# A graph transformer layer on eight cores: the order of loads, half-tile beats, and one weighing piece per pair

### What does this kernel compute?

```python
# layer 0: masked attention with 8 heads of 32
q, k, v = x @ Wq + bq, x @ Wk + bk, x @ Wv + bv          # split into heads
logits = where(adj > 0, q @ k.T / sqrt(32), -1e9)
o = softmax(logits) @ v                                   # per head, put side by side
x = layernorm(x + relu(o @ Wo + bo))
# layer 1: graph attention
h = x @ W.T;  f1 = h @ a1;  f2 = h @ a2
e = where(adj == 0, -1e9, leaky_relu(f1 + f2.T, 0.2))
x = layernorm(x + elu(softmax(e) @ x))
```

### Which lines change?

Every round becomes two beats, and each operation's offset is given in beats, so an operation can stand half a tile earlier or later than before. With it:

- SyncE's queue now loads Wk right behind the two halves of xT, ahead of the first adjacency tile and Wv, and the two broadcast biases (bv, bo) move to it as well. ScalarE's queue keeps Wq, bq and bk.
- The two halves of the weighing, which stood one tile apart (`WEIGH`, `WEIGH + 1`), stand in the same beat: 16 matmuls of 256 columns one behind the other.
- The bias and copy of a projection (`QK_TAKEN`, `FIRST_QK_TAKEN`) no longer has to stand in the round of its matmuls; for batch 1 it stands up to one tile behind them.
- The first half of V of batch 0 is projected in beat 6 (tile 3), ahead of the second unit of scores in beat 8; it stood behind it before (tile 4).
- The closing layer norm has its own lists: `ADD`, `SPREAD2`, `POWER2`, `NORMAL2`. Row tile 5 is normalised (beat 201) before the sum of row tile 7 (beat 202), not after it.

The tiles that VectorE copies out (3 and 7 of each 8) are the same as before.

```diff
-KEEP_WARM = {0: 8, 8: 16, 11: 4}
+KEEP_WARM = {0: 8, 16: 16, 22: 4}
+BEATS = 2
+TURN, TAKE_ACT, TAKE_DVE = (8, 7, 8)
+INVERT, WIDEN, SPREAD, TAKE_SCALES = (9, 11, 15, 15)
+SCORES, WEIGH, WEIGH_REST, NORMALISE = (0, 17, 17, 20)
+PROJECT_OUT, RESIDUAL, STATISTICS, DEVIATION, POWER, NORMAL, COLUMNS = (20, 22, 23, 26, 26, 31, 34)
+FIRST_QK, FIRST_QK_TAKEN = ((3, 6), (3, 4))
+FIRST_V, FIRST_V_TAKEN = ((6, 11), (6, 14))
+NEXT_QK, QK_TAKEN = ((28, 36, 48, 56), (30, 38, 48, 58))
+NEXT_V, V_TAKEN = ((64, 70), (66, 74))
+GRAPH, TAKE_F2 = ((94, 150), (94, 150))
+ADD = (126, 134, 158, 176, 184, 190, 198, 202)
+SPREAD2 = (134, 158, 176, 184, 190, 196, 202, 204)
+NORMAL2 = (157, 176, 185, 191, 197, 201, 205, 207)
...
-        TURN, INVERT, SPREAD, WEIGH, PROJECT_OUT = 4, 5, 7, 8, 10
-        FINISH = (63, 67, 79, 88, 92, 95, 98, 101)
-        FIRST_QK, FIRST_V = {2: 1, 3: 2}, {0: 4, 1: 6}
-        NEXT_QK, NEXT_V, FOLD = (14, 18, 24, 28), (32, 36), 16
...
             sp.dma_start(xT_in[0][:, c, :], xT[0, c * P:(c + 1) * P, :]).then_inc(d_xT[0][c], 16)
+            sp.dma_start(wk[:], Wk.rearrange(by_feature, p=P)).then_inc(d_wk, 16)
             sp.dma_start(adj_in[0][:, 0, :], adj[0, 0:P, :]).then_inc(d_adj[0][0], 16)
             sp.dma_start(wv[:], Wv.rearrange(by_feature, p=P)).then_inc(d_wv, 16)
+            sp.dma_start(bv_all[:], bv.rearrange("(a d) -> a d", a=1).to_broadcast([P, D])).then_inc(d_bv, 16)
...
-            act.dma_start(wk[:], Wk.rearrange("(c p) n -> p c n", p=P)).then_inc(d_wk, 16)
-            act.dma_start(bv_all[:], bv.rearrange("(a d) -> a d", a=1).to_broadcast([P, D])).then_inc(d_bv, 16)
-            act.dma_start(bo_all[:], bo.rearrange("(a d) -> a d", a=1).to_broadcast([HD + 1, D])).then_inc(d_bo, 16)
...
             for n in range(ROUNDS):
-                scores(unit_at(n))
+                scores(unit_at(n - SCORES))
                 weigh(pair_at(n - WEIGH), 0)
-                weigh(pair_at(n - WEIGH - 1), 1)
-                turn(n - TURN)
+                weigh(pair_at(n - WEIGH_REST), 1)
+                turn(tile_at(n - TURN))
```

More of the change, by code:

```diff
@@ L24 @@
 PROB_BUFS = 8
-DVE_TAKES = 4
+DVE_TILES = (3, 7)
 DVE_MASKS = 2
 WARM_UPS = 12
-KEEP_WARM = {0: 8, 8: 16, 11: 4}
+KEEP_WARM = {0: 8, 16: 16, 22: 4}
[4 more added lines that the diff above has]
+PROJECT_OUT, RESIDUAL, STATISTICS, DEVIATION, POWER, NORMAL, COLUMNS = (20, 22, 23, 26, 26, 31, 34)
+ROW_APART = 4
+FIRST_QK, FIRST_QK_TAKEN = ((3, 6), (3, 4))
+FIRST_V, FIRST_V_TAKEN = ((6, 11), (6, 14))
+NEXT_QK, QK_TAKEN = ((28, 36, 48, 56), (30, 38, 48, 58))
+NEXT_V, V_TAKEN = ((64, 70), (66, 74))
+FOLD, FOLD_TAKEN, LOW_BO = (33, 33, 37)
+GRAPH, TAKE_F2 = ((94, 150), (94, 150))
+SCORE = ((8, 14, 24, 32), (10, 15, 20, 24))
+EXP = ((10, 17, 26, 36), (10, 16, 22, 28))
+RECIP = ((17, 26, 34, 42), (19, 24, 29, 37))
+TURN_GRAPH = ((16, 25, 37, 38), (16, 22, 27, 34))
+TAKE_GRAPH = ((16, 25, 36, 40), (16, 22, 28, 34))
+SUM = ((24, 32, 40, 56), (23, 28, 34, 40))
+ELU = ((24, 32, 40, 54), (22, 28, 34, 41))
+ADD = (126, 134, 158, 176, 184, 190, 198, 202)
+SPREAD2 = (134, 158, 176, 184, 190, 196, 202, 204)
+POWER2 = (136, 160, 174, 184, 192, 196, 202, 204)
+NORMAL2 = (157, 176, 185, 191, 197, 201, 205, 207)
 def build_program(nc, x, xT, adj, Wq, bq, Wk, bk, Wv, bv, Wo, bo, W1, a1, a2, out):
@@ L46, in build_program @@
     SCALE = float(HD) ** -0.5
-    ROUNDS = TILES + PER_B + 10
+    ROUNDS = BEATS * (TILES + PER_B + 12)
+    ROW_FIRST = BEATS * (PAIR + HG)
     IS_Q = (True, False, False, True)
@@ L145, in build_program, with tile_at, unit_at @@
         held = sem("held")
[L148 to L152, removed]
+        def tile_at(m):
+            n, rest = divmod(m, BEATS)
+            return n if 0 <= n < TILES and not rest else None
+        def unit_at(m):
+            n = tile_at(m)
+            return n // HG if n is not None and n % HG == 0 else None
         def unit(u):
@@ L157, in unit, with pair_at, row_at, graph_at @@
             return 2 * pair + k % 2, k // 2
-        def pair_at(n):
-            u = unit_at(n)
+        def pair_at(m):
+            u = unit_at(m)
             return u // 2 if u is not None and u % 2 else None
[L164 to L171, removed]
+        def row_at(m):
+            pair, k = divmod(m - ROW_FIRST, BEATS * 2 * PAIR)
+            return 2 * pair + k // ROW_APART if 0 <= pair < ROWS // 2 and k in (0, ROW_APART) else None
+        def graph_at(m):
+            return [(b, m - first) for b, first in enumerate(GRAPH) if m >= first]
+        def place_of(m, beats):
+            return beats.index(m) if m in beats else None
         def by_dve(n):
-            return n % DVE_TAKES == DVE_TAKES - 1
+            return n % PAIR in DVE_TILES
         def taken(n):
-            dve = (n + 1) // DVE_TAKES
+            dve = sum(by_dve(k) for k in range(n + 1))
             return dve, n + 1 - dve
@@ L185, in took @@
             return (dve_took, dve) if by_dve(n) else (act_took, act)
-        ROW_FIRST, ROW_APART = PAIR + HG, 2
-        TURN, INVERT, SPREAD, WEIGH, PROJECT_OUT = 4, 5, 7, 8, 10
[L190 to L197, removed]
-        FINISH = (63, 67, 79, 88, 92, 95, 98, 101)
-        FIRST_QK, FIRST_V = {2: 1, 3: 2}, {0: 4, 1: 6}
-        NEXT_QK, NEXT_V, FOLD = (14, 18, 24, 28), (32, 36), 16
         def at_stage(b, k, stage):
@@ L212, in ring_order @@
             for n in range(ROUNDS):
-                if tile(n - TURN):
-                    yield "turn", 0, n - TURN
+                if tile_at(n - TURN) is not None:
+                    yield "turn", 0, tile_at(n - TURN)
                 if pair_at(n - SPREAD) is not None:
@@ L219, in ring_order @@
                     yield "wo", 0, r
[L220 to L225, removed]
+                if n in FIRST_QK:
+                    yield "qk", 0, 2 + FIRST_QK.index(n)
+                if n in FIRST_V:
+                    yield "v", 0, FIRST_V.index(n)
                 if n in NEXT_QK:
@@ L246, in bank_of @@
             return ring[ring_place[use] % RING_BANKS]
-        def finish_at(n, behind):
-            r = FINISH.index(n) - behind if n in FINISH else -1
-            return r if r >= 0 else None
         def freed(name, b, i):
@@ L281, in _ @@
             by_feature = "(c p) n -> p c n"
-            sp.dma_start(xT_in[0][:, 0, :], xT[0, 0:P, :]).then_inc(d_xT[0][0], 16)
-            sp.dma_start(xT_in[0][:, 1, :], xT[0, P:2 * P, :]).then_inc(d_xT[0][1], 16)
+            for c in range(FT):
+                sp.dma_start(xT_in[0][:, c, :], xT[0, c * P:(c + 1) * P, :]).then_inc(d_xT[0][c], 16)
+            sp.dma_start(wk[:], Wk.rearrange(by_feature, p=P)).then_inc(d_wk, 16)
             sp.dma_start(adj_in[0][:, 0, :], adj[0, 0:P, :]).then_inc(d_adj[0][0], 16)
             sp.dma_start(wv[:], Wv.rearrange(by_feature, p=P)).then_inc(d_wv, 16)
+            sp.dma_start(bv_all[:], bv.rearrange("(a d) -> a d", a=1).to_broadcast([P, D])).then_inc(d_bv, 16)
             for t in range(1, NT):
@@ L290, in _ @@
             sp.dma_start(wo[:], Wo.rearrange(by_feature, p=P)).then_inc(d_wo, 16)
+            sp.dma_start(bo_all[:], bo.rearrange("(a d) -> a d", a=1).to_broadcast([HD + 1, D])).then_inc(d_bo, 16)
             sp.dma_start(rows[0][:], x[0].rearrange("(t p) d -> p t d", p=P)).then_inc(d_rows[0], 16)
@@ L358, in _ @@
             for n in range(ROUNDS):
[L359 to L364, removed]
+                widen(unit_at(n - WIDEN))
+                power1(row_at(n - POWER))
+                power2(place_of(n, POWER2))
+                layer, t = divmod((n // BEATS - 8) // HG, NT)
+                if n % (BEATS * HG) == 0 and layer == 0:
                     mask_attention(1, t)
-                elif n % HG == 0 and 0 < layer <= B:
+                elif n % (BEATS * HG) == 0 and 0 < layer <= B:
                     mask_graph(layer - 1, t)
-            power2(ROWS - 1)
         @block.tensor
@@ L437, in turn @@
             def turn(n):
-                if not tile(n):
+                if n is None:
                     return
@@ L554, in _ @@
             for n in range(ROUNDS):
-                scores(unit_at(n))
+                scores(unit_at(n - SCORES))
                 weigh(pair_at(n - WEIGH), 0)
-                weigh(pair_at(n - WEIGH - 1), 1)
-                turn(n - TURN)
+                weigh(pair_at(n - WEIGH_REST), 1)
+                turn(tile_at(n - TURN))
                 spread_scales(pair_at(n - SPREAD))
                 project_out(row_at(n - PROJECT_OUT))
[L561 to L566, removed]
+                if n in FIRST_QK:
+                    project(0, 2 + FIRST_QK.index(n))
+                if n in FIRST_V:
+                    project_v(0, FIRST_V.index(n))
                 if n in NEXT_QK:
@@ L599, in take_turned @@
             def take_turned(n):
-                if not tile(n) or by_dve(n):
+                if n is None or by_dve(n):
                     return
@@ L631, in graph @@
             def graph(b, k):
-                if k == 0:
```

(51 more changed lines are left out.)

### What does the profiler show before the change?

The page is one execution under the profiler, slowest core; times in us unless marked ns, Lnnn a source line. Parts: engine busy times, 40 slices in busy tenths (PEclk is TensorE's granted clock), DMA queues, the critical chain, the costliest instruction groups (busy, mean ns, idle before and its releaser), DMA issues. The chain is left out here.

```text
span 160.0 us, 2940 instructions; the slowest of 8 cores (155.3 to 160.0 us)
## 1 busy us (share of the span) xinstructions
PE 135.6 (85%) x956; PEld 84.5 (53%) x956; DVE 102.0 (64%) x331; ACT 97.3 (61%) x238; POOL 44.6 (28%) x57
## 2 busy tenths in 40 slices
PE   7636796999998999969999698899799799889940
PEld 7401143864573665447577365366547567437830
DVE  0000255687347768397757896969969545799983
ACT  0320063769979596765749859998939940236840
POOL 3202710325441502653250391500400010210232
PEclk9995579999999999999999999999999999999997
DMA  4979991000000000000000000000000000000212
GB/s 90 248 179 198 335 301 67 4 0 4 0 4 0 0 0 4 0 0 0 6 0 0 0 4 0 2 0 4 2 2 0 0 4 0 0 33 0 68 66 98
DMA packets 6074, 6.90 MB, mean 43 GB/s; under 512 B 1035, under 2 KB 4524, under 8 KB 6060
## 3 DMA queue, kind: packets, MB, share of 16 engines
q1 hardware_dynamic: 5040, 6.03, 12.5%
q10 hardware_dynamic: 1020, 0.69, 2.4%
HBM read 5.67 MB, written 1.05 MB: 42 GB/s over the span
## 5 line engine op out<-in xcount | busy, mean ns | idle before, releaser
L596 ACT ACTIVATE probs<-probs,shift 128x512 f32<-128x512 f32 x64 | 46.3, 728 | 12.4 <-DVE shift L737 12.1
L737 DVE CUSTOM_DVE_ANT_0 probs<-score_bank,mask_a 128x512 f32<-128x512 f32 x64 | 42.6, 682 | 10.7 <-issue 7.0
L607 ACT COPY pT<-ring 128x512 f32<-128x512 f32 x48 | 28.1, 585 | 18.4 <-PE ring L446 18.2
L446 PEld LDWEIGHTS ring<-ident,probs 128*128 128x128 f32 x256 | 28.2, 140 | 16.2 <-issue 13.2
L446 PE MATMUL ring<-ident,probs 128*128 128x128 f32 x256 | 35.9, 279 | 0.7 <-ACT pT L607 0.5
L434 PE MATMUL score_bank<-k_f,q_f 32*128 32x512 f32 x128 | 19.2, 670 | 5.2 <-DVE shift L737 4.2
L323 POOL COPY rden_wide<-rden 128x128 f32<-128x128 f32 x16 | 4.9, 304 | 48.2 <-DVE rden L755 48.1
L467 PE MATMUL o_bank<-pT,v 128*32 128x256 f32 x256 | 16.9, 385 | 0.0
L748 DVE COPY pT<-ring 128x512 f32<-128x512 f32 x16 | 11.0, 687 | 7.5 <-PE ring L446 7.5
L543 PE MATMUL ring<-rows,g_pT 128*128 128x256 f32 x64 | 15.3, 385 | 0.5 <-DVE pT L748 0.4
L338 POOL TENSOR_SCALAR mask_g<-adj_in 128x512 bf16<-128x512 int32 x8 | 15.5, 1934 | 0.7
(11 more groups left out here) (92 smaller groups left out, 174.7 us busy)
## 6 DMA issues: line engine op xcount, KB each, us to landing
adj_in<-in_adj SPq DMA_DIRECT2D x8, 256.0 KB, 8.6
xT_in<-in_xT SPq DMA_DIRECT2D x4, 256.0 KB, 10.1
rows<-in_x SPq DMA_DIRECT2D x2, 512.0 KB, 11.3
out_x<-g_p SPq DMA_DIRECT2D x4, 128.0 KB, 1.7
out_x<-adj_in SPq DMA_DIRECT2D x4, 128.0 KB, 1.7
wq<-in_Wq ACTq DMA_DIRECT2D x1, 256.0 KB, 6.3
wv<-in_Wv SPq DMA_DIRECT2D x1, 256.0 KB, 8.5
wk<-in_Wk ACTq DMA_DIRECT2D x1, 256.0 KB, 10.9
```

The costliest lines, as they stand in the source:

```text
L446: mm = pe.transpose(bank[:, t * P:(t + 1) * P], probs[n % PROB_BUFS][:, t * P:(t + 1) * P], ident[:])
L596: act.activation(masked, masked, ACT.Exp, scale=-1.0, bias=shift[:, n:n + 1], accum_out=den[:, u, j:j + 1]).then_inc(exp_done, 1)
L607: act.copy(pT[w % 2][:, j, :, half * P:(half + 1) * P], bank_of("turn", 0, n)[:].rearrange("p (t q) -> p t q", t=NT)).then_inc(act_took, 1)
L737: dve.tensor_tensor_reduce(probs[n % PROB_BUFS][:], score_bank[j][:], mask_a[b][:, t, :], -SCALE, BIG, ALU.add, ALU.min, shift[:, n:n + 1] ...
```

### How long did it take before?

| | |
|---|---|
| time, median of 3 (range) | 162.48 us (161.99 to 162.74) |
| profiled execution: its time / span of its slowest core | 162.04 us / 160.0 us |
| spans of the eight cores | 155.3 to 160.0 us |
| TensorE matmul busy | 135.6 us (85%) |
| VectorE / ScalarE / GpSimd busy | 102.0 / 97.3 / 44.6 us |
| mean granted TensorE clock, slowest core | 0.963 |

### What did the forecast say?

TensorE was taken to bound the kernel after 24 us, one load (Wk) the opening. 162.5 less 4.5, 0.8 and 0.3 is 156.9; a little added for ring collisions gives 157.3 us, between 154.3 and 161.0 in 8 cases of 10.

### Did it help?

Faster: a run takes 9.2% less time than it did.

| | before | after |
|---|---|---|
| time, median (range) | 162.61 us (161.99 to 163.29) | 148.53 us (147.29 to 148.84) |
| ratio, 95% interval | | 0.908 (0.897 to 0.919) |
| profiled execution: time / span of its slowest core | 162.04 / 160.0 us | 147.29 / 145.6 us |
| median span of the eight cores | 158.15 us | 141.95 us |
| TensorE / VectorE / ScalarE busy, slowest core | 135.6 / 102.0 / 97.3 us | 129.9 / 102.6 / 96.4 us |

What follows compares the result with a forecast made beforehand.

Steps and rivals of the forecast that it cites:

- the opening: Start of the kernel, up to about 24 us: Wk landing earlier and a steadier clock save 4.5 us in all.
- the middle: Behind the opening: taking projection results a tile later at some places, and the first V earlier, give about 0.8 us.
- the end: Tail: normalising row tile 5 ahead of the last sum takes off 0.41 us at most, say 0.3 us.
- the clock might then stay up: Opening, K's projection: with the wait for Wk gone, the clock may not drop, saving up to 1.7 us.
- What the opening saves passes through: After 24 us: TensorE bounds the kernel and its loads are in, so the opening's saving should reach the end.
- The first V piece: Ahead of the second unit's scores: put there, it should give about 0.8 us together with results taken a tile later.
- the late copies: Middle: projection results taken a tile later, against VectorE's 2.25 us wait; about 0.8 us together with the first V.
- The weighing only moves: Weighing of V: two pieces of 1.07 us become one of about 2.1 us, with nothing removed.
- The strongest way to the other side: Wk no earlier (shared DMA limit), eight weighing pieces each delaying a transpose 0.3 us more: about 164.5 us; slower, chance 0.12.

### Why the prediction missed the size

The direction and the size of the opening came out, the latter partly by luck; the stage behind it was mis-sized nine times over: 0.8 us for the middle and 0.3 us for the end were forecast, and 10.0 us were measured for both together. The main cause of the 14.1 us is that operations moved by half a tile to one and a half no longer stand at waits in the in-order programs of the engines, together with the weighing in one piece: that took the stretch from the second unit of scores to the end from 134.1 to 124.1 us. The rest is the new order of loads, which alone gave 4.5 us.

- **The opening, forecast 4.5 us.** The forecast was that Wk, issued third on SyncE's queue and no longer on ScalarE's, would land some 3.5 us earlier, and that the clock might then stay up. With the new loads alone the kernel took 157.9 us against 162.4 us, 4.5 us less. The sum is right, its terms are not: on the slowest core of the new kernel K's projection began 2.4 us sooner (13.23 to 10.84 us), ran 0.4 us shorter (3.65 to 3.28 us, its clock still fell), and the way from the first to the second unit of scores became 1.7 us shorter, for which the forecast had no term. There the scores took 1.14 us in place of 2.09 and the next projection 1.98 in place of 2.95, at the full clock, less 0.2 us for a V piece put in. Together that is the 4.5 us by which the second unit started sooner (25.99 to 21.49 us); on the median core it was 6.2 us. Nine extra matmuls in the old kernel's wait for Wk, with the loads as before, took the same 1.7 us out between the first and second units on the median core by the clock alone. The two slowest cores gain less than the others: they stood 1.89 and 2.60 us at K's bias, which is sorted ahead of K's projection, and on the first of them Wk, too, landed last of all eight, 8.7 us after its issue. (The 16 matmuls of K's projection that the forecast counts are records, two to a matmul.)
- **What the opening saves passes through: right.** With the new loads alone, the stretch from the second unit of scores to the end was 134.1 us, the same as before to a tenth.
- **The middle, forecast 0.8 us: this is the step that failed.** The forecast took TensorE, busy for 85% of the old kernel's span, as the limit of everything behind 24 us, and priced the moved operations by one wait of VectorE for a projection, of 2.25 us. That wait, at 24.58 us, even stands in the opening, ahead of the second unit; its like in the middle is one of 2.16 us at 67.73 us. Four groups of places, each put back alone in the new kernel, lengthened the stretch from the second unit to the end (124.1 us): the projections' by 4.1 us, the weighing's by 2.0, the graph's and closing norm's by 2.4, the attention chain's by 4.6. Together they are worth 10.0 us, and so overlap by 3. Thus no single one of them is the cause. What went is in the main time in which TensorE, with a fixed order, stood at waits for copies, banks and maxima: the waits that the trace shows on it behind the start of the second unit fell from 9.4 to 4.5 us, on every core. A V piece that now fills a wait ahead of the second unit is worth 2.0 us more, and the edges of the weighing pieces 0.9 us; the last 2.2 us lie in time that is counted busy, where no row names them. With the projections put back, VectorE stood 1.49 us at a projection's result, and 4 us later TensorE waited 1.25 us for a maximum; in the new kernel neither wait is there. The Trainium skill, PSUM — Partial Sum Buffer, Engine vs sequencer instructions, states the order that this goes by: the queues of ScalarE, VectorE and GpSimd are strict FIFO, and matmuls start and complete in program order. The traces agree.
- **Why it could have been seen.** In the old trace the same matmuls took unlike times: from the fourth unit to the fifth 6.8 us, from the eighth to the ninth 8.4 us, with a wait of 1.47 us for a maximum at its end (the first rows below); the new kernel takes 6.7 us for both. A count of TensorE's idle time understates what can be had, probably since the ends of matmuls are modelled: between the 15th and 16th units the old rows show 1.2 us of waits (0.18, 0.61, 0.40), and 2.2 us went.
- **The first V piece was in the forecast, and too small.** Moving it (1.9 us of matmuls) into an existing wait of 1.45 us lengthened the way to the second unit by 0.2 us and shortened the next by 2.0 us. The forecast put it together with the late copies at 0.8 us.
- **"The weighing only moves": wrong.** The forecast took each matmul group by its own duration (1.07 us); from its start to the next instruction it is 1.00 us, and two such pieces became one of 1.87 us. That removed 0.13 us at each of seven pairs, 0.9 us (the eighth stood in one piece before), and in all the merge is worth 2.0 us: with two pieces put back, the stretch took 126.1 us against 124.1. The Trainium skill, TensorEngine Tiling (Array Packing), Key Properties, says that changing the tiling mode drains TensorE; here the pieces use 128 x 32 tiles between matmuls on tiles of other shapes, 128 x 128 and 32 x 128, and one piece in place of two halves the changes. The trace agrees with a cost of that kind, 0.13 us per piece saved; no run here isolates it from other costs of a piece's edge. The strongest way to the other side, that long pieces hold up the transposes, didn't come true on balance.
- **The end, forecast 0.3 us.** The step that was forecast, row tile 5 normalised ahead of the last sum and not behind it, was sized right: from the last sum to the end the median core takes 5.2 us in the new kernel, 5.5 us in the old one and 5.5 us with the closing layer norm and the graph put back. But the whole way from the last unit of scores to the end is 1.7 us less, and the rest lies ahead of the last sum: the weighing, graph and attention places each put back lengthened this way by 0.5, 0.5 and 0.9 us.

The rows of the kernel before for the equal units (slowest core): the scores of the fourth, fifth and eighth unit, VectorE's wait for a projection, and the scores of the ninth:

```profile
36.63 1.14 PE L434 MATMUL score_bank<-k_f,q_f 32*128 32x512 f32 x8
...
43.47 1.14 PE L434 MATMUL score_bank<-k_f,q_f 32*128 32x512 f32 x8
...
63.25 1.14 PE L434 MATMUL score_bank<-k_f,q_f 32*128 32x512 f32 x8
...
67.73 0.75 DVE L706 TENSOR_SCALAR q_f<-ring,bias_f 128x512 f32<-128x512 f32 x1 [2.16 <-PE ring L396]
...
71.63 1.14 PE L434 MATMUL score_bank<-k_f,q_f 32*128 32x512 f32 x8 [1.47 <-DVE shift L737]
```

At the end, the last sum of the kernel before, ahead of the normalisation of row tile 5 (VectorE, slowest core):

```profile
154.56 0.42 DVE L844 SCALAR_TENSOR_TENSOR adj_in<-adj_in,rows 128x256 f32<-128x256 f32 x1
154.90 0.41 DVE L881 TENSOR_SCALAR adj_in<-adj_in,mv,rstd 128x256 f32<-128x256 f32 x1
```

and of the kernel after, the normalisation first and the sum behind it:

```profile
140.05 0.40 DVE L886 TENSOR_SCALAR adj_in<-adj_in,mv,rstd 128x256 f32<-128x256 f32 x1
140.37 0.42 DVE L849 SCALAR_TENSOR_TENSOR adj_in<-adj_in,rows 128x256 f32<-128x256 f32 x1
```

What stays open: which of the attention chain's offsets carries most of the 4.6 us (they were put back together; one place in the trace shows the spreading of the scales), why the clock fell late on three cores (in the last section) and one more core took 0.8 us longer than its neighbours, where the last 2.2 us of the 10.0 went, and how much of the gain of the merged weighing is the change of tile shape.

### What carries over to other kernels?

When every engine carries out a fixed program in order, a busy share of 90% is no proof that the engine is the limit: compare stretches with the same matmuls, and take the fastest one as what each could cost. A result should be copied out a little later than it is made, and independent work put in front of a wait rather than behind it; moves of half a tile to one and a half were worth more here (10.0 us) than the late load (4.5 us). Parts of such a gain overlap, so undo each alone before adding them up. Measure such changes on a stretch that no load holds up, where most cores agree to 0.3 us, since the slowest core's loads blur the time.

### What did the runs show of the hardware?

- Landing times differ widely between cores of one execution: Wk took 8.1 to 10.9 us from issue to landing in the kernel before and 5.5 to 8.7 us when issued third on the other queue. A core that is late at the start stays late to the end, since the rest takes the same 124.1 to 124.3 us on all eight.
- On the slowest core of the kernel before TensorE had nothing to do from 9.45 us until Wk came at 13.23 us, and the granted clock fell from 1.00 to 0.50 (1.2 GHz) within this wait, between 11.5 and 12 us. It was back at 1.00 from 22 us on, when matmuls had run one behind the other since 17.85 us. One core of this kernel, which waited 2.10 us for Wk, kept 1.00. The dip made the first scores 2.09 us and the next projection 2.95 us, against 1.14 and 1.98 us.
- Three cores, one each in the kernel before, in the same kernel with the new loads and in the one with the extra matmuls, fell to a clock of 0.57, 0.60 and 0.73 in a 4 us slice behind the waits between the 15th and 16th units; that interval took 10.1 to 10.25 us there against 8.6 us. None of the eight cores of the kernel after did so in its profiled execution.
